# Table loads of ScalarE, an early gelu, and the order of the weight loads in a recurrent kernel

## The edit

Each of Sqrt, Gelu and Sigmoid gets a one-column activation on a zeroed tile ahead of its first use. The adapter's gelu stands ahead of step 0. The loads of wh1 and wz1 go from ScalarE's queue to SyncE's, behind urz and uh. The tail's loads, and with them the adapter's large weights, are issued one turn later.

```diff
+        tables = sb("tables", [P, 4])
+        table_in = sem("table_in")
...
-        WEIGHT_LOADS = [(urz, "urz"), (uh, "uh")]
-        SECOND_LOADS = [(wh1, "wh1"), (wz1, "wz1")]
+        WEIGHT_LOADS = [(urz, "urz"), (uh, "uh"), (wh1, "wh1"), (wz1, "wz1")]
...
-            next_turn(0, [(dst[:], io[name], tail_in) for dst, name in TAIL_LOADS])
+            next_turn(0)
+            next_turn(1, [(dst[:], io[name], tail_in) for dst, name in TAIL_LOADS])
             for w in range(4):
-                next_turn(w + 1, [(w2[w][:, s], io["w2"][:, w, s], w2_in[w]) for s in range(2)])
-            with sp.Fori(5, TURNS) as n:
+                next_turn(w + 2, [(w2[w][:, s], io["w2"][:, w, s], w2_in[w]) for s in range(2)])
+            with sp.Fori(6, TURNS) as n:
...
-            for dst, name in SECOND_LOADS:
-                act.dma_start(dst[:], io[name]).then_inc(weights_in, 16)
...
+            act.wait_ge(table_in, 1)
+            act.activation(tables[:, 1:2], tables[:, 0:1], ACT.Sqrt).then_inc(table_in, 1)
             act.wait_ge(bits_set, 1)
...
             act.wait_ge(zero_done, 1)
-
-            def hidden():
-                act.wait_ge(hid_copied, 1)
-                for m in range(HALVES):
-                    act.activation(hid_f[:, m], hid_raw[:, m], ACT.Gelu, bias=bias1[:, m:m + 1]).then_inc(hid_done, 1)
+            act.activation(tables[:, 2:3], tables[:, 0:1], ACT.Gelu).then_inc(table_in, 1)
+            act.wait_ge(hid_copied, 1)
+            for m in range(HALVES):
+                act.activation(hid_f[:, m], hid_raw[:, m], ACT.Gelu, bias=bias1[:, m:m + 1]).then_inc(hid_done, 1)
+            act.activation(tables[:, 3:4], tables[:, 0:1], ACT.Sigmoid).then_inc(table_in, 1)
...
-                    if first and u == LAG:
-                        hidden()
...
+            dve.memset(tables[:], 0.0).then_inc(table_in, 1)
             dve.memset(zero_z[:], 0.0).then_inc(zero_done, 1)
...
-            pe.wait_ge(weights_in, 16 * len(WEIGHT_LOADS + SECOND_LOADS))
+            pe.wait_ge(weights_in, 16 * len(WEIGHT_LOADS))
```

## What the kernel has to compute

```python
# x: (32, 256, 256), cond: (32, 256)
# first: gated recurrent unit
z = sigmoid(x_t @ W_z + h @ U_z + cond @ C_z + b_z); r = sigmoid(x_t @ W_r + h @ U_r + cond @ C_r + b_r)
h = (1 - z) * h + z * tanh(x_t @ W + (r * h) @ U + cond @ C + b)
# second: leaky unit
h = tanh(h * (1 - alpha) + sigmoid(h @ Wh.T + x_t @ Wz.T + b) * x_t)
# third: gated linear recurrence with normalised gates, by cumulative sums and products
# fourth: adapter
c = layernorm(cond) * gamma + beta
w = gelu(c @ W1 + bias1) @ W2 + bias2          # low-rank factors a1, b1, a2, b2 of each sequence
mid = gelu(x @ base_down + (x @ a2) @ b2); out = x + mid @ base_up.T + (mid @ b1) @ a1
```

## The kernel as it stood

| what | before |
|---|---|
| time, median of 3 runs (range) | 986.1 us (985.35 to 988.47) |
| span of the profiled execution | 989.0 us |
| busy: PE, DVE, ACT, POOL | 95%, 81%, 65%, 22% |
| adapter's first matmul (L781) starts | 15.77 us |
| table load ahead of the first sigmoid (L382) | 18.41 to 19.69 us |
| idle of PE marked "issue", 17 to 44 us | 9.2 us, 6 times |
| granted PE clock, 10 to 20, 20 to 30, 30 to 40, 48 to 60 us | 0.50, 0.67, 0.50, 1.00 |
| matmuls of PE, 30 to 40 and 60 to 100 us | 365 and 3402 |

### Its profile

One profiled execution on the slowest core, in us unless ns is written; L12 is line 12 of the kernel. 1 busy time (PEld: TensorE's weight loads), 2 busy tenths in 40 slices (PEclk: granted clock), 3 DMA queues, 4 the chain that ended last, 5 costly groups with the idle time before them and its releaser, 6 DMA issues.

```text
span 989.0 us, 112546 instructions
## 1 busy us (share of the span) xinstructions
PE 943.0 (95%) x50966; PEld 766.4 (77%) x50966; DVE 802.5 (81%) x2372; ACT 647.3 (65%) x2862; POOL 221.2 (22%) x430
## 2 busy tenths in 40 slices
PE   6699999999999999999999999969999999999996
PEld 5699999999999999999999998335555555555554
DVE  2378778878788778777878787799999999999992
ACT  2478777777777777777777776336455556555552
POOL 0011111111111111111111111324434334434340
PEclk7699999999999999999999999979999999999998
DMA  6113312310010100100101001100011000001001
GB/s 218 41 55 112 110 50 95 111 35 27 24 37 24 37 24 27 34 27 24 37 24 37 24 27 33 28 1 25 24 37 34 24 24 24 24 31 41 24 24 43
DMA packets 38294, 42.01 MB, mean 42 GB/s; under 512 B 5120, under 2 KB 31232, under 8 KB 37120
## 3 DMA queue, kind: packets, MB, share of 16 engines
q1 hardware_dynamic: 36832, 40.55, 13.2%
q10 hardware_dynamic: 1440, 1.18, 0.4%
HBM read 32.80 MB, written 8.91 MB: 42 GB/s over the span
## 4 chain that ended last, share of the span: by engine, by line
PE 57%; DVE 29%; issue 7%; ACT 4%; DMA 1%; ACTq 1%; POOL 0%; DVEq 0%; POOLq 0%
PE bank L788 30%; PE bank L734 22%; DVE arena L667 10%; DVE early L686 4%; DVE early L677 4%; ACT cand_kept L391 2%; DVE early L690 2%; DVE early L684 2%; DVE early L671 2%; DVE early L665 2%; DVE none_h L604 2%; PE bank L906 2%; PE bank L923 1%; DMA bias<-in_bias 1%; PE bank L877 1%
## 5 line engine op out<-in xcount | busy, mean ns | idle before, releaser
L734 PE MATMUL bank<-x_ahead,early 128*32 128x64 f32 x12376 | 345.7, 224 | 5.9 <-ACT bank L358 3.2
L734 PEld LDWEIGHTS bank<-x_ahead,early 128*32 128x32 f32 x12376 | 239.7, 111 | 3.3 <-issue 3.3
L788 PE MATMUL bank<-none_h,early 128*32 128x32 f32 x16384 | 203.1, 199 | 8.8 <-issue 4.9
L280 POOL TENSOR_TENSOR x<-x_f,h_gx 128x64 f32 x256 | 87.6, 342 | 529.4 <-PE bank L788 528.3
L788 PEld LDWEIGHTS bank<-none_h,early 128*32 128x32 f32 x16384 | 180.6, 110 | 27.4 <-DVE none_h L604 13.5
L906 PE MATMUL bank<-x,wl 128*128 (+1 forms) x384 | 182.3, 614 | 0.9 <-DVE rank_rows L646 0.9
L788 PE MATMUL bank<-rh_f,early 128*32 128x32 f32 x8192 | 151.0, 199 | 5.0 <-DVE rh_f L592 2.2
L906 PEld LDWEIGHTS bank<-x,wl 128*128 128x128 f32 x384 | 69.2, 192 | 89.0 <-issue 89.0
L788 PEld LDWEIGHTS bank<-rh_f,early 128*32 128x32 f32 x8192 | 122.1, 112 | 7.0 <-DVE rh_f L592 5.0
L604 DVE TENSOR_TENSOR_SCAN none_h<-zero_z,cand_kept 128x64 f32<-128x64 f32 x512 | 121.6, 279 | 5.3 <-ACT cand_kept L391 3.9
L402 ACT ACTIVATE h_gx<-h_pre 128x64 f32<-128x64 f32 x256 | 68.7, 268 | 81.0 <-DVE h_pre L630 81.0
(11 more groups left out here) (95 smaller groups left out, 1294.4 us busy)
## 6 DMA issues: line engine op xcount, KB each, us to landing
x_in<-in_x SPq DMA_DIRECT2D x34, 256.0 KB, 2.7
x_ahead<-in_x SPq DMA_DIRECT2D x130, 64.0 KB, 1.8
arena<-in_w SPq DMA_DIRECT2D x8, 1024.0 KB, 5.6
out<-y SPq DMA_DIRECT2D x32, 256.0 KB, 2.5
rank_rows<-in_bias_rows SPq DMA_DIRECT2D x1, 1024.0 KB, 5.0
arena<-scratch SPq DMA_DIRECT2D x64, 16.0 KB
early<-in_cx SPq DMA_DIRECT2D x1, 768.0 KB, 4.5
early<-in_wx SPq DMA_DIRECT2D x1, 768.0 KB, 6.3
```

The lines of the kernel that those rows point to most:

```text
L280: pool.tensor_tensor(x2[:, :, :, s], x1_f[:, u % LOOP], h1_gx[:, u % 2, :, :, 0], ALU.add).then_inc(x2_done, 1)
L734: mm = pe.matmul(out[32 * j:32 * j + 32], weights(k, j, m), moving(k), start=False, stop=False, tile_position=(0, 32 * j), skip_group_chec ...
L788: mm = pe.matmul(out[32 * j:32 * j + 32], weights(k, j, m), moving(k), start=False, stop=k == 1, tile_position=(0, 32 * j), skip_group_che ...
```

## A guess before measuring

With TensorE busy for 95% of the span, mostly on the recurrence's matmuls, only the kernel's head could give: 1.7 (start) + 1.1 (gelu) + 2.4 (fetch stalls) = 5.2 us off 986.1, so 980.9 us, range 977.5 to 984.0.

## Timing with the edit

New time over old: 0.9956, so close to no change.

The changed kernel takes 983.06 us (median of 7 runs, 981.23 to 984.40); the kernel before takes 986.10 us (median of 7 runs, 985.35 to 988.47). The ratio is 0.9956, with a 95% interval from 0.9943 to 0.9970, so the change is a small gain that is clear of the noise: 3.0 us by the medians, 4.3 us by the ratio.

A forecast was written before the change was run, and what follows sets the result against it.

The forecast's parts named there:

- The stalls are instruction fetches, and other loads lengthen them: TensorE's first loop pass: stalls marked issue are instruction fetches about every 3.75 us; moving the loads later saves 2.4 us.
- the 0.8 us: TensorE's first loop pass: part taken off the 1.60 us stall that falls in wl2's load, by moving that load later.
- The moved loads cost nothing in their new place: Later turn: the moved loads run beside steady steps, as the adapter's second weights did, at no visible cost.
- An earlier start: Kernel start: adapter matmul at 13.5 us instead of 15.73, 2.2 us less; gelu ahead of first sigmoid 0.53 us; net 1.7 us.
- 2.2 us for the transfer: Kernel start: bias1 issued about 1 us earlier with 0.5 MB less before it, so the adapter matmul comes 2.2 us earlier.
- The gelu taken out of the steps: First steps: the gelu and its two table loads, 40.94 to 44.07 us, leave; saves 1.1 us.
- Its own idle there was near 1 us: First steps, at the gelu and table loads: TensorE had matmuls for most of that time and idled near 1 us.
- The strongest way to the other side: Head and turn 1: fetches keep their pace, moved loads delay x_ahead and code fetches; 2 us lost, 988.0 us; slower 0.03.
- Its first half: TensorE's first loop pass: the instruction fetches keep their own pace whatever the start, so nothing is gained.

## Afterwards

### Why the prediction came near: two terms too large, one missing

The forecast was 980.9 us, 5.2 us less than before, in a range of 977.5 to 984.0 us; measured were 983.06 us, 3.0 us less by the medians and 4.3 us by the ratio. The direction and the range held. The main cause of the gain is the later issue of the tail's loads: TensorE's first pass over its loop waits for its own instructions, and a 1 MB transfer beside it makes it wait longer. That part alone, put into the kernel before, gave 984.5 us against 987.0 us, a ratio of 0.9972 (0.9957 to 0.9987).

- The stalls are instruction fetches, and other loads lengthen them (forecast 2.4 us): right. In the traces of all eight kernels the stalls stand at the same places, 128 matmuls with their 128 weight loads apart. The queues of the changed kernel over 20 to 38 us (GB/s in 40 slices; queue: packets, MB, share) show one fetch of 16 KB for each, alone in its slice (36 GB/s in 0.45 us):

```profile
GB/s 0 36 0 0 0 0 0 0 36 0 0 0 0 0 0 0 0 0 36 141 16 7 0 0 0 36 0 0 0 0 0 0 0 36 0 18 0 0 0 0
...
q8 instruction: 5, 0.08, 1.9%
```

  TensorE works through 128 such matmuls in 1.5 us at full clock (3402 matmuls in 40 us of the steady part) and in 2.3 us at a mean granted clock of 0.63 (22.91 to 25.18 us), but the blocks come 3.5 to 4.6 us apart. A fetch takes 0.9 to 1.4 us in the queue, and TensorE resumes 1.1 to 1.5 us after its end.

  What the loads change is when a fetch starts. In the kernel before, queue 8 starts none from 19.3 to 23.6 us, while queue 1 moves the 1 MB load (issued at 19.34 us, landed at 24.36 us); the next fetch comes behind that (first line: 19.3 to 23.6 us; second: 23.6 to 24.0 us):

```profile
q1 hardware_dynamic: 273, 1.11, 75.0%
...
q8 instruction: 1, 0.02, 14.6%
```

  With the tail's loads in the first turn the second fetch after the loop's entry starts 5.0 to 5.5 us after the first (three traces), with them a turn later 3.4 to 3.9 us (five traces). No run shows why a fetch holds back for such a load.

  From entering the loop to the end of the stall in the fourth step it took a median of 20.3 us with the early loads (19.25 to 20.49) and of 17.4 us with the late ones (16.90 to 17.90). The difference is 3.0 us; in the two traces that the forecast was about it is 2.6 us. The timed runs give less: 2.5 us for the later loads alone, and 1.3 us by the ratios with the loads put back in the changed kernel, whose interval overlaps.

  One reading of the forecast was off by a block: it took the 0.8 us from the stall of 1.60 us, but that stall ends 3.75 us behind the one before it, like its neighbours. The block that the second large load delays is the next, 4.57 us behind, 0.82 us more.

  The Trainium skill, "Runtime: NRT & Kernel Launch", section "Instruction fetch mechanics", has blocks of 16 KiB with 256 instructions, fetched by the sequencer's own DMA queue; the trace agrees with both. The same section has the cost of a new block "mostly hidden". Here the measurement decides otherwise: 7.7 us of stalls are left in the head of the changed kernel.
- The moved loads cost nothing in their new place: right. From the sixth to the sixteenth output both kernels take 22.3 to 22.4 us, and over the next turn, where the loads now are, the traces stay 5.0 to 5.1 us apart.
- An earlier start (forecast 1.7 us): right in kind, too large. bias1 landed 1.36 us earlier and the loop was entered 1.35 us earlier. The forecast had 2.2 us for the transfer: taking 0.5 MB off its queue shortened it only from 10.09 to 9.79 us, and the rest is its earlier issue, 1.06 us. Behind the gelu, the first sigmoid started 1.05 us earlier (18.65 us in place of 19.70). And not all of an earlier entry reaches the steps. With the two weights put back on ScalarE's queue the loop was entered 1.06 us later, at 17.32 us, but the stall in the fourth step ended only 0.51 us and the sixth output 0.70 us later. The changed kernel entered the loop 1.45 us ahead of the kernel before with the later loads alone, and that stall ended 0.45 us ahead. By these shares, a third to two thirds of 1.35 us, the start is worth 0.4 to 0.9 us, an estimate. The table load ahead of the layer norm brought nothing by itself where bias1 landed last, as in the kernel before, in the changed one and with the weights put back, where TensorE waited 5.16 us for it; only in the trace with the tail's loads put back did the layer norm's result come last (the matmul at 13.30 us). This is a wait that had two enders, and only the later one counts. The time of this part wasn't resolved (983.66 us with the weights back, ratio 0.9965, 0.9952 to 0.9977).
- The gelu taken out of the steps (forecast 1.1 us): this is the step that the traces don't bear out. "Its own idle there was near 1 us" was read rightly (0.99 us), but how much of ScalarE's 3.1 us of tables and gelu TensorE waits for hangs on TensorE's clock. At full clock ahead of this point the idle was 0.91 to 0.99 us in three traces. With the gelu put back into the changed kernel TensorE ran at half clock there (granted 0.50), and the idle was 0.46 us. From the end of the fourth step's stall to the sixth output that kernel took 10.7 us, against 10.4 to 10.6 us in the three kernels with the early gelu and late loads, which ran at half clock there too: 0.1 to 0.3 us. The kernel before with late loads, with the late gelu but at full clock, took 10.0 us, so a comparison across clocks says nothing of the gelu. No trace shows the early gelu at full clock. The timed runs don't settle it: 984.87 us with the gelu put back, ratio 0.9969 (0.9957 to 0.9981) against 0.9956 (0.9943 to 0.9970), 1.3 us in favour of the early gelu if it is real. So the term is 0.1 to 0.3 us in these traces, and its worth in time stays open.
- What the forecast left out: the memset that feeds the table loads. It adds one instruction to VectorE's program, and VectorE then stalls about 2 us ahead of its first reciprocal of the tail, 620 us later. All five kernels with the memset on VectorE have this stall (1.97 to 2.25 us), the three without have none. It fits a wait for instructions as well: in all five a fetch of 8 KB starts 0.2 to 0.5 us into the stall and ends 1.3 to 1.4 us before the reciprocal, while in the three others the same fetch starts 0.2 us behind the reciprocal's start and is hidden by its 3.35 us. At the third reciprocal the stall is worth 1.5 to 1.7 us: that reciprocal starts 30.40 us after the last step's output without it, 31.86 to 32.15 us after it with the stall. Part of that comes back later in the tail. With the memset moved to GpSimd the kernel took 982.14 us, 0.9 us less than the changed kernel (1.3 us by the ratios); with the memset alone added to the kernel before, 988.06 us against 986.99 us, 1.1 us more. Neither is separated by its interval, the stall itself is.
- The strongest way to the other side, with fetches at a pace of their own whatever the start and the moved loads delaying the next turn (988.0 us), didn't occur. Its first half is true in part: a third to two thirds of an earlier entry were lost in the waits for instructions.

The sum as the runs have it: 0.4 to 0.9 us for the start, 2.6 to 3.0 us for the loads by the traces (1.3 to 2.5 us by the timed runs), 0.1 to 0.3 us for the gelu, about 1 us back for VectorE's stall. By the traces that makes 2.1 to 3.2 us, beside 3.0 us by the medians and 4.3 us by the ratio. Another 0.5 to 1.1 us may lie in the steady turns: a turn of 16 steps takes 35.97 to 35.98 us in the kernels with both the early gelu and the memset on VectorE, and 36.01 to 36.04 us in the other five. Nothing in the diff changes a loop's work, so it may be the place of the loops' code, but no run isolates that.

### What to carry to other kernels

In the first pass over a long loop body the engine may wait for its own instructions, and this shows as idle time marked "issue" at equal numbers of instructions; large loads that nobody needs yet are then better issued after that pass (here worth 2.5 us of 987 us). What another engine does in such a wait is free, so a saving there must be counted against the wait that ends last, and over more than one trace. Two traces are compared only over stretches at the same granted clock. An added instruction, however small, can open a stall much later in its engine's program: put it on the engine whose later stalls are off the chain.

### What the runs showed of the hardware

- One 4-column memset (0.06 us) on VectorE caused a stall of 1.97 to 2.25 us about 620 us later, in five kernels of five; on GpSimd it caused none.
- In the first pass over TensorE's loop an instruction block of 16 KB became usable every 3.5 to 4.0 us while nearly nothing else was moved (five traces), more than twice the 1.5 us in which TensorE works through it at full clock. Beside a 1 MB load the next fetch started 5.0 to 5.5 us after the last one, not 3.4 to 3.9 us.
- The granted clock at the end differs between executions of like kernels: the same 16 matmuls took 3.65, 5.34 and 6.18 us in three traces (the changed kernel, the one with the gelu put back, the kernel before), and the stretch from the last reciprocal to the end took 32.9 to 36.0 us. That is as much as the whole effect studied here, so two profiles alone would have shown 7.8 us where the timed runs show 3.0 to 4.3 us.
